# Layer 3: scores of the first two relations made while the third's product runs, joined by a running maximum

### What is the reference?

```python
def rgat_conv(x, W, q, k, b, src, dst, etype, heads, out_ch, n_nodes):
    xr = jnp.einsum('nd,rdf->rnf', x, W)
    oi = xr[etype, dst]
    oj = xr[etype, src]
    qi = oi @ q
    kj = oj @ k
    alpha = jax.nn.leaky_relu(qi + kj, NEG_SLOPE)
    m = jax.ops.segment_max(alpha, dst, num_segments=n_nodes)
    e = jnp.exp(alpha - m[dst])
    z = jax.ops.segment_sum(e, dst, num_segments=n_nodes)
    a = e / (z[dst] + EPS)
    msg = (a[:, :, None] * oj.reshape(-1, heads, out_ch)).reshape(-1, heads * out_ch)
    out = jax.ops.segment_sum(msg, dst, num_segments=n_nodes)
    return out + b
...
h = rgat_conv(x, W1, q1, k1, b1, src, dst, edge_type, HEADS1, OUT1, n)
h = jax.nn.elu(h)
out = rgat_conv(h, W2, q2, k2, b2, src, dst, edge_type, HEADS2, OUT2, n)
```

### Which lines change?

In the first conv the dot products of the first two relations, and the spreading and the scores of all four heads for these, are placed between the parts of the third relation's product; afterwards only the third relation's part (`scores_late`) is made and the two minima are joined (`lowest3`). Turned weights and scores get buffers of their own for each head, and the turns of two heads are put ahead of the first sum. In the second conv the scores, the exponentials, the weights and even the sums of the first two relations are made from their own minimum while the third's product runs; the third relation's are made against the joined minimum, and the first sum is rescaled by the exponential of the difference when both are added to X. The lines left out of the diff allocate `run3` (128x8) and a larger `low3`, and repeat unchanged context.

```diff
--- before.py
+++ after.py
...
@@ -226,16 +227,17 @@
             return buf[:, v % 2 * RN:(v % 2 + 1) * RN]
 
         def score3(v):
-            return by_parity(Hs[:, 1, :], v)
+            return Hs[:, :, :].rearrange("p a b -> p (a b)")[:, v % H3 * RN:(v % H3 + 1) * RN]
 
         def weight3(v):
-            return by_parity(tmp[:, 2, :], v)
+            return by_parity(elT[:, 2, :] if v % H3 < 2 else tmp[:, 2, :], v)
 
         def weight3_T(v):
-            return by_parity(Hs[:, 0, :], v)
-
-        def bank3(v, j):
-            return (SB, AC)[v % 2][:, j, 0:RN]
+            return by_parity(elT[:, v % H3 // 2, :], v)
+
+
+        early3 = Hs[:, :, :].rearrange("p a b -> p (a b)").rearrange("p (v n) -> p v n", v=H3)[:, :, 0:2 * P]
+        late3 = Hs[:, :, :].rearrange("p a b -> p (a b)").rearrange("p (v r n) -> p v r n", v=H3, r=REL)[:, :, 2, :]
...
@@ -829,14 +831,6 @@
                     pe.wait_ge(ev("x_lo"), 2 * layer + a)
                 dense_split(pair, L3W[layer, r, a])
 
-            def last_product(mid):
-
-                for h in range(2):
-                    for a in range(2):
-                        split_half(HP[:, h, 0:HALF], L3W[1, REL - 1, a], h, a == 0, a == 1)
-                    if h == 0:
-                        mid()
-
...
@@ -855,23 +849,30 @@
                                      start=k == 0, stop=k == KT - 1)
                 last.then_inc(ev("qk_dot"), 1)
 
-            def spread3(v):
-
-                pe.wait_ge(ev("qk_out"), 1 if v < H3 else 2)
-                if v >= 2:
-                    pe.wait_ge(ev("scored3"), v - 1)
-                k = H3 + v if v < H3 else 9
-                for r in range(REL):
-                    last = pe.matmul(bank3(v, 0)[:, r * P:(r + 1) * P], qkn[:, k, r:r + 1].broadcast_to((P, P)), ident[:, :],
+            def spread_early():
+
+                pe.wait_ge(ev("qk_out"), 1)
+                pe.wait_ge(ev("xr_out"), 2)
+                for v in range(H3):
+                    for r in range(2):
+                        last = pe.matmul(SB[:, v // 2, (v % 2 * 2 + r) * P:(v % 2 * 2 + r + 1) * P],
+                                         qkn[:, H3 + v, r:r + 1].broadcast_to((P, P)), ident[:, :], start=True, stop=True)
+                    if v % 2:
+                        last.then_inc(ev("spread_early"), 1)
+
+            def spread_late():
+                pe.wait_ge(ev("qk_out"), 2)
+                for v in range(H3):
+                    last = pe.matmul(AC[:, 1, v * P:(v + 1) * P], qkn[:, H3 + v, 2:3].broadcast_to((P, P)), ident[:, :],
                                      start=True, stop=True)
-                last.then_inc(ev("spread3"), 1)
+                last.then_inc(ev("spread_late"), 1)
 
...
-                    last = pe.transpose(bank3(v, 1)[:, r * P:(r + 1) * P], weight3(v)[:, r * P:(r + 1) * P], ident[:, :])
+                    last = pe.transpose(SB[:, v % 2, r * P:(r + 1) * P], weight3(v)[:, r * P:(r + 1) * P], ident[:, :])
                 last.then_inc(ev("turned3"), 1)
 
...
@@ -891,52 +892,86 @@
             product_chunk(SB, 1, 1, 1)
             xr_scores(0)
             pe.wait_ge(ev("xr_out"), 1)
-            last_product(lambda: xr_T(1))
-            xr_scores(1)
-            keep_busy(2, SB[:, 1, :])
-            pe.wait_ge(ev("xrT_out"), 2)
-            for h in range(2):
+
+            def late_half(h, a):
+                split_half(HP[:, h, 0:HALF], L3W[1, REL - 1, a], h, a == 0, a == 1)
+
+            def late_T(h):
                 pe.wait_ge(ev("xr_out"), REL + h)
+                pe.wait_ge(ev("xrT_out"), 2)
                 for k in range(3 * h, 3 * h + 3):
                     last = pe.transpose(block_of(TP, k), G[:, 2, k * P:(k + 1) * P], ident[:, :])
                 last.then_inc(ev("xrT"), 1)
-            keep_busy(4, SB[:, 1, :])
+
+            late_half(0, 0)
+            xr_T(1)
+            late_half(0, 1)
+            xr_scores(1)
+            late_half(1, 0)
+            spread_early()
+            late_T(0)
+            late_half(1, 1)
+            keep_busy(2, AC[:, 1, :])
+            late_T(1)
+
+            pe.wait_ge(ev("qk_out"), 1)
             for h in range(2):
                 pe.wait_ge(ev("xrT_out"), REL + h)
                 for k in range(3 * h, 3 * h + 3):
                     last = pe.matmul(AC[:, 0, 16:24], G[:, 3, k * P:(k + 1) * P], qk[:, k, :], start=k == 0, stop=k == KT - 1)
             last.then_inc(ev("qk_dot"), 1)
-            keep_busy(4, SB[:, 1, :])
-            for v in range(3):
-                spread3(v)
-            keep_busy(5, TP[:, 0, :])
+            keep_busy(2, TP[:, 0, :])
+            spread_late()
+            keep_busy(12, TP[:, 0, :])
             turn3(0)
-            spread3(3)
-            for v in range(1, H3):
-                turn3(v)
-                sum3(v - 1)
-            keep_busy(3, SB[:, 0, :])
-            sum3(H3 - 1)
+            turn3(1)
+            for v in range(H3):
+                sum3(v)
+                if v + 2 < H3:
+                    turn3(v + 2)
             keep_busy(8, SB[:, 0, :])
             transposes(5, tmp[:, 0, :])
             for r in range(REL - 1):
                 for a in range(2):
                     product_chunk((HP, SB)[r], 2, r, a)
+            def spread2(r0, r1, bank, n):
+
+                pe.wait_ge(ev("qk_out"), n)
+                for r in range(r0, r1):
+                    last = pe.matmul(bank[:, (r - r0) * P:(r - r0 + 1) * P], qkn[:, 9, r:r + 1].broadcast_to((P, P)), ident[:, :],
+                                     start=True, stop=True)
+                last.then_inc(ev("spread2"), 1)
+
+            def turn2(r0, r1, bank, n):
+                pe.wait_ge(ev("weights2"), n)
+                for r in range(r0, r1):
+                    last = pe.transpose(bank[:, (r - r0) * P:(r - r0 + 1) * P], weight3(H3)[:, r * P:(r + 1) * P], ident[:, :])
+                last.then_inc(ev("turned2"), 1)
+
+            def sum2(r0, r1, pair, h, n):
+                pe.wait_ge(ev("turned2_out"), n)
+                for r in range(r0, r1):
+                    last = pe.matmul(pair[:, h, 0:HALF], weight3_T(H3)[:, r * P:(r + 1) * P], half(G[:, r, :], h),
+                                     start=r == r0, stop=r == r1 - 1)
+                last.then_inc(ev("early_sum" if r0 == 0 else "summed_h"), 1)
+
             pe.wait_ge(ev("xr_out"), REL + 2)
-            for a in range(2):
-                xt_ready(4, a)
-                dense(halves(HP), left_x, L3W[2, 2, a], range(3 * a, 3 * a + 3), a == 0, a == 1, None, "xr_half" if a else None)
-            keep_busy(12, AC[:, 1, :])
-            spread3(H3)
-            keep_busy(14, AC[:, 1, :])
-            turn3(H3)
-            keep_busy(4, AC[:, 1, :])
-            pe.wait_ge(ev("turned3_out"), H3 + 1)
-            for h in range(2):
-                for r in range(REL):
-                    last = pe.matmul(HP[:, h, 0:HALF], weight3_T(H3)[:, r * P:(r + 1) * P],
-                                     half(G[:, r, :], h), start=r == 0, stop=r == REL - 1)
-                last.then_inc(ev("summed_h"), 1)
+            xt_ready(4, 0)
+            dense(halves(HP), left_x, L3W[2, 2, 0], range(0, 3), True, False)
+            spread2(0, 2, AC[:, 0, :], 3)
+            xt_ready(4, 1)
+            dense(halves(HP), left_x, L3W[2, 2, 1], range(3, 6), False, True, None, "xr_half")
+            turn2(0, 2, AC[:, 1, :], 1)
+            keep_busy(2, SB[:, 1, :])
+            sum2(0, 2, TP, 0, 1)
+            spread2(2, 3, SB[:, 0, :], 4)
+            sum2(0, 2, TP, 1, 1)
+            keep_busy(5, SB[:, 1, :])
+            turn2(2, 3, SB[:, 1, :], 2)
+            keep_busy(2, AC[:, 1, :])
+            pe.wait_ge(ev("xr_out"), REL + 5)
+            for h in range(2):
+                sum2(2, 3, HP, h, 2)
...
 
             def exp3(v):
                 act.wait_ge(ev("lowest3"), v + 1)
-                if v >= 2:
-                    act.wait_ge(ev("turned3"), v - 1)
-                act.activation(weight3(v), score3(v), ACT.Exp, bias=low3[:, v % 2:v % 2 + 1], scale=-1.0).then_inc(ev("exped3"), 1)
+                act.activation(weight3(v), score3(v), ACT.Exp, bias=low3[:, 2, v:v + 1], scale=-1.0).then_inc(ev("exped3"), 1)
 
             def turned3_out(v):
                 act.wait_ge(ev("turned3"), v + 1)
-                if v >= 2:
-                    act.wait_ge(ev("summed3"), v - 1)
-                act.activation(weight3_T(v), bank3(v, 1), ACT.Copy).then_inc(ev("turned3_out"), 1)
+                act.activation(weight3_T(v), SB[:, v % 2, 0:RN], ACT.Copy).then_inc(ev("turned3_out"), 1)
 
             x_hi(4)
             for a in range(2):
@@ -1210,14 +1241,24 @@
                     act.wait_ge(used, L3W[2, r, 1] + 1)
                     act.activation(cols(G[:, r, :]), two((HP, SB)[r % 2]), ACT.Copy).then_inc(ev("xr_out"), 1)
                     continue
+
+                act.wait_ge(ev("lowest2"), 1)
```

(126 more changed lines are left out.)

### What does the profiler show before the change?

One profiled execution on the slowest core, in us unless ns is written; L12 is line 12 of the kernel. 1 busy time (PEld: TensorE's weight loads), 2 busy tenths in 40 slices (PEclk: granted clock), 3 DMA queues, 4 the chain that ended last, 5 costly groups with the idle time before them and its releaser, 6 DMA issues.

```text
span 462.5 us, 6065 instructions
## 1 busy us (share of the span) xinstructions
PE 430.4 (93%) x2382; PEld 346.7 (75%) x2382; DVE 231.4 (50%) x521; ACT 134.2 (29%) x195; POOL 5.6 (1%) x17
## 2 busy tenths in 40 slices
PE   5988499999999999999999999998989989969994
PEld 4555288778766689999579979975456669968983
DVE  5542765976653367520044430024684656278743
ACT  1120453345121320000148840100123227446410
POOL 2000000000000000000000000000000000000000
PEclk9999799999999999999999979999999999999998
DMA  8996999999988706999982003483997938400000
GB/s 292 383 386 175 389 401 402 402 400 401 372 305 264 248 1 235 365 401 398 311 291 91 0 2 131 144 288 122 294 330 302 395 122 303 174 1 1 0 1 34
DMA packets 43539, 110.52 MB, mean 239 GB/s; under 512 B 6404, under 2 KB 7025, under 8 KB 43256
## 3 DMA queue, kind: packets, MB, share of 16 engines
q1 hardware_dynamic: 43080, 110.12, 65.4%
q10 hardware_dynamic: 432, 0.02, 0.1%
HBM read 109.74 MB, written 0.39 MB: 238 GB/s over the span
## 4 chain that ended last, share of the span: by engine, by line
PE 61%; issue 19%; SPq 8%; DVE 7%; ACT 2%; DMA 2%; POOL 0%; POOLq 0%; DVEq 0%
PE AC L438 17%; PE AC L670 10%; PE HP L438 3%; SPq L397 2%; PE AC L728 2%; PE HP L453 2%; PE HP L452 2%; PE HP L451 2%; PE SB L774 2%; PE TP L534 2%; DMA raw<-L_gnn_W_dram 2%; PE HP L758 2%; PE TP L758 2%; SPq L317 2%; PE AC L788 2%
## 5 line engine op out<-in xcount | busy, mean ns | idle before, releaser
L438 PE MATMUL AC<-raw,elT 128*128 128x384 f32 x256 | 87.8, 496 | 0.0
L438 PEld LDWEIGHTS AC<-raw,elT 128*128 128x128 f32 x256 | 48.3, 195 | 30.4 <-issue 2.4
L1238 DVE TENSOR_TENSOR parts<-raw,parts 128x1152 fp32r<-128x1152 f32 x40 | 52.5, 1355 | 33.0 <-ACT parts L956 32.6
L956 ACT ACTIVATE parts<-raw 128x1152 fp32r<-128x1152 f32 x40 | 44.8, 1158 | 17.1 <-DMA raw<-L_gnn_W_dram 11.5
L670 PE MATMUL AC<-lay,raw 128*128 128x128 f32 x432 | 48.9, 275 | 0.0
L670 PEld LDWEIGHTS AC<-lay,raw 128*128 128x128 f32 x432 | 48.5, 192 | 0.2 <-issue 0.2
L438 PE MATMUL HP<-raw,xT 128*128 128x384 f32 (+1 forms) x120 | 45.7, 530 | 0.1
L451 PE MATMUL HP<-parts 128*128 128x384 f32 x96 | 34.5, 359 | 1.2 <-DVE parts L1243 0.6
L438 PEld LDWEIGHTS HP<-raw,xT 128*128 128x128 f32 x120 | 22.1, 191 | 17.2 <-issue 8.6
L453 PE MATMUL HP<-parts 128*128 128x384 f32 x96 | 32.1, 335 | 0.0
L452 PE MATMUL HP<-parts 128*128 128x384 f32 x96 | 32.1, 335 | 0.0
(11 more groups left out here) (217 smaller groups left out, 581.4 us busy)
## 6 DMA issues: line engine op xcount, KB each, us to landing
raw<-L_gnn_W_dram SPq DMA_DIRECT2D x42, 1152.0 KB, 11.9
raw<-L_gnn_W_type_dram SPq DMA_DIRECT2D x12, 1152.0 KB, 6.5
raw<-L_gnn_W_dram SPq DMA_DIRECT2D x16, 768.0 KB, 5.7
raw<-L_gnn_msg_W_dram SPq DMA_DIRECT2D x6, 1152.0 KB, 13.2
raw<-L_gnn_agg_W_dram SPq DMA_DIRECT2D x4, 1152.0 KB, 6.9
G<-L_gnn_a_src_dram SPq DMA_DIRECT2D x10, 384.0 KB, 11.5
G<-L_gnn_a_dst_dram SPq DMA_DIRECT2D x10, 384.0 KB, 13.1
raw<-L_gnn_W_dram SPq DMA_DIRECT2D x6, 384.0 KB, 5.8
```

Of the source, the lines that this page charges most:

```text
L438: last = pe.matmul(o, left(kt), w[:, j, a:b], start=start and j == 0, stop=stop and j == k - 1)
L956: act.activation(hi_of(k), half_of(k), ACT.Copy).then_inc(ev("hi_made"), 1)
L1238: dve.tensor_tensor(lo_of(k), half_of(k), hi_of(k).bitcast(F32), ALU.subtract).then_inc(ev("lo_made"), 1)
```

### What were the times without the change?

| what | value |
|---|---|
| time, median of 3 runs | 461.7 us (460.39 to 464.29) |
| the profiled execution's own time | 464.32 us |
| its span | 462.5 us |
| mean granted TensorE clock | 0.983 of full speed |
| busy: TensorE matmul, VectorE, ScalarE | 430.4, 231.4, 134.2 us |
| granted clock, 388.0 to 457.4 us of the span | 1.00 |
| DMA share from 400.5 to 457.4 us | at most 0.01 |

### What was expected?

The prediction took a chain of small tiles handed between TensorE, VectorE and ScalarE, at full clock, as the bound. 1.3 us lost in the first conv and 2.9 gained in the second gave 461.7 to 460.1 us, range 457.6 to 462.8.

### Did it help?

New time over old: 0.9952, so close to no change.

| | before | after |
|---|---|---|
| time, median | 460.71 us (458.42 to 464.74, 20 runs) | 459.08 us (457.98 to 461.01, 20 runs) |
| ratio after to before | | 0.9952, 95% interval 0.9932 to 0.9973 |
| span of the profiled execution | 462.5 us | 455.9 us |
| layer 3, from its first operation to the end of the span | 86.24 us | 83.12 us |
| of it, up to the second conv's first product | 47.74 us | 48.12 us |

The kernel became faster by 0.5%: 0.0048 x 460.71 = 2.2 us, with an interval of 1.2 to 3.1 us.

A forecast was written before the change was run, and what follows sets the result against it.

The forecast's parts named there:

- The second conv was put at 2.9 us: Second conv: the last statistics, which ended at 457.97, should end 2.9 us earlier relative to the conv's start.
- The third relation's spread: Second conv: the spread for the late relation was to start 0.5 us later.
- Four products taken out from behind the weights: Second conv: only two of six sum products, about 0.67 us each, were to stay behind the late relation's weights.
- The narrower operations: Second conv: the late relation's operations were to be a third as wide; no separate time was given.
- VectorE's 2.1 us of extra work: Second conv: extra rescaling and joining on VectorE were to take 2.1 us, partly under the sums.
- The first conv's loss: First conv: the last sum was to end near 421.6 instead of 420.26, 1.3 us lost.
- the last product would end 5 us later: First conv: wait, moved dot products, spreading and turns were to make the last product end some 5 us later.
- The 1.8 us in it for the spreading: First conv, TensorE: 16 spreading matmuls at the pace of six in 0.83 us were to take 1.8 us.
- the sum for ScalarE: First conv, from the first exponential: four exponentials, four copies, three weight roundings and one wait, 8.6 us against 10.0 before.
- the full clock of the trace before: Both convs: the granted clock is full throughout, 1.00.
- the strongest road to a slower kernel: First conv: TensorE's new waits lower its clock, some 6 us of products at half speed, 466 us; slower by over 1% 0.06.
- The wait itself: First conv: TensorE waits in order for the second turned copy, behind ScalarE's copy of the product's first half, about 1.6 us.

### Why the prediction came out right, and where its terms were off

The main cause of the outcome is the second conv. From its first product to the end of the span it took 38.50 us before and 35.00 after; with its part of the change alone it took 35.06, and that kernel was 0.6% faster than before (0.9939, 0.9910 to 0.9967). With the first two relations' sums put back behind the third's weights it took 36.98. So 2.0 us of the gain are sums hidden under the third relation's scores. The other 1.5 us are put down to its narrower operations, which no run took away alone: from the spread of its dot products to its finished weights the kernel took 4.05 us before and 2.51 after.

- **The forecast** was 460.1 us, 1.6 us less than before, with no change clear of 1% the likeliest. Measured were 2.2 us (1.2 to 3.1). Direction and size held, the size partly by luck: with the clock full, layer 3 became 3.1 us shorter in the traces, twice the forecast, because the loss was put too high and the gain too low. The timed gain is smaller than that, probably by the falls of the clock that the sum left out.
- **The second conv was put at 2.9 us and gave 3.5.** The mechanism was right, and the terms mis-sized. The third relation's spread was to come 0.5 us later and came 0.18 us later in the conv. Four products taken out from behind the weights were to save some 2.7 us (four of about 0.67); that leg, with the turn and the copy of the weights in it, became 2.99 us shorter. These two make up the 0.6 us. The narrower operations and the share of VectorE's 2.1 us of extra work that shows had no price of their own; they measured 1.54 us gained and 0.87 us lost, together about what the forecast left for them. VectorE's joining of the early sums runs almost wholly under TensorE's last sum, and the last statistics follow the end of that sum by 2.12 us where it had been 1.25.
- **The first conv's loss was put at 1.3 us and is 0.4 at full clock.** That the last product would end 5 us later was right (401.98 + 3.48 against 400.47 us), as was the first exponential, within 0.2 us. (The 1.8 us in it for the spreading is not what six matmuls in 0.83 us give by proportion, 2.2; from the first of the sixteen to TensorE's next instruction the trace has 1.78.) The failed step is the sum for ScalarE: the prediction added whole durations and came to 8.6 us from the first exponential to the last copy; it took 7.75. Operations that follow each other without a wait overlap by about 0.1 us in the trace (one of 0.61 us starts at 410.46, the next at 410.96), and there are nine such pairs. The Trainium skill states the same of consecutive ScalarE operations, about 93 ns, in "ScalarE: Activation LUTs", section "What ACT_TABLE_LOAD costs"; the trace agrees.
- **The clock did not stay full.** The prediction took the full clock of the trace before for granted in its sum, and named its fall after TensorE's new waits as the strongest road to a slower kernel, at 466 us. It does fall, in two of the three profiles of kernels with this first conv: the granted clock was 0.76 and 0.71 for 3.6 us behind a wait of 1.28 us, and the first conv then took 49.7 us instead of 48.1. One of the two is the first conv's part of the change alone, which was 0.4% slower than before (1.0040, 1.0015 to 1.0065). In the two profiles with the first conv of before, and in the one with the wait removed, this place had 1.00. So the road to slower is real and cost 1.6 us there, not the some 6 us that were feared; that the wait brings the fall rests on these six profiles. The first conv of before is not free of such falls: with the second conv's part of the change alone the clock was 0.75 and 0.68 in two stretches of 3 us among its sums, around waits of 1.47 and 1.17 us. The kernel before has the same waits (1.46 and 1.17 us) and kept 1.00. That fall cost no more than 0.25 us.
- **The wait itself was foreseen, its price was not seen whole.** It was put at 1.6 us and was 1.28. With ScalarE's two copies exchanged, so that TensorE finds the turned tile ready, the first conv took 46.57 us, and the kernel 455.51 us, 1.0% under before (0.9900, 0.9867 to 0.9933). The early scores do pay in the first conv, by 1.2 us against before, once this wait is gone; as the change stands the wait eats that, and sometimes more.

The falls of the clock are also the likely reason why the timed gain is smaller than the traced one. The trace gives 86.24 - 83.12 = 3.1 us where the clock holds, and 1.6 us less, 1.5 us, where it falls; the timed 2.2 us lies between. Without the wait both agree: 4.7 us traced, 4.6 timed. It is not shown, since the times also hold the falls in the layers ahead: of 32 executions of the kernel before, the twelve with a mean granted clock of 0.977 to 0.983 took 461.7 to 464.0 us, and the six with 0.995 or 0.996 took 458.5 to 459.3. How often the clock falls at this place over many executions was not measured.

### What carries over to other kernels?

When work is moved into the middle of an in-order engine's program, look at what the engine that feeds it does just then: here one copy queued ahead of the one that was needed cost 1.55 us in the traces at full clock, half of what the change gained there (3.1), and by the times about as much as the change gained (4.6 us without the wait against 2.2). Price a chain of small steps by the difference of whole legs between two fixed points, since adding durations misses the overlap of neighbours, and let the parts that can be summed early (here with a running minimum) go under the wait for the last part. And compare profiled spans only from a point where both traces have done the same work.

### What did the runs show of the hardware?

Behind a pause of 1.28 us in a long, dense stretch of matmuls the granted clock fell to the lower level in two of three profiles. In these two it fell 1.4 and 2 us after the pause, when TensorE was already at work again: first on twelve matmuls of 8 columns, then on 384-column ones, which went from a start every 0.17 us to one every 0.32. Behind the same pause, in the same code of the first conv, the clock stayed at 1.00 in the third. The Trainium skill ("TensorE: Matmul & The Clock Gate", section "What's actually happening") says that the gate follows how busy TensorE has been recently and that the place where it switches varies from run to run. The runs agree with the second; on the first they show only that the falls in the first conv came behind pauses.

A fall of the clock also explains most of a difference that had nothing to do with the change: at 270 to 285 us the clock was 0.77 in the profile of before and 1.00 in that of after, and 2.5 of the 3.48 us by which layer 3 began apart arose there. The profile with the second conv's part alone had 0.77 there too and also lost 2.5 us against that of after.
